# A gated recurrence with a feed-forward part: eight time steps per pass instead of four, six split weights streamed from DRAM

## What was changed

A window has 8 steps, so there are 16 windows and 512 columns. A product's output tile of 128 x 512 fp32 fills one PSUM bank, four banks serve all eight products in turn, and the hand-over between engines goes by tiles instead of halves. Six fp32 weights (w_r, w_z, cond, key, gate, value) are split once, stored to DRAM, and loaded again in every pass, tile by tile, into two SBUF buffers as the tiles of the product before come free; w_h and the fp16 weights stay. The matmuls of the products between step products are cut into smaller pieces.

```diff
-STEPS = 4
+STEPS = 8
 WINDOWS = T // STEPS
 N = STEPS * B
-        wt = {n: sb("w_" + n, [P, 2, KT, D], F32R) for n in W32}
-        wt |= {n: sb("w_" + n, [P, 2, KT, D], F16) for n in W16}
+        kept_split = {n: nc.dram_tensor("kept_" + n, (P, KT, 2 * D), F32, kind="Internal").ap() for n in STREAMED}
+        homes = [sb(f"home{i}", [P, KT, 2, D], F32R) for i in range(3)]
+        wt = {n: sb("w_" + n, [P, 2, KT, D], F16) for n in W16}
-        ps_even = [psum(f"ps_even{h}", [P, HALF, N]) for h in range(2)]
-        ps_odd = [psum(f"ps_odd{h}", [P, HALF, N]) for h in range(2)]
+        ps = [psum(f"ps{m}", [P, N]) for m in range(KT)]
...
+            def load_split(name, home, j):
+                sp.dma_start(homes[home][:, j].rearrange("p c d -> p (c d)").bitcast(F32), kept_split[name][:, j])\
+                    .then_inc(home_in[home][j], 16)
...
+            def window(g, proj=True, first=False):
+                q = g - 1
+                reset_update(g, 0)
+                attn(q)
+                hidden_proj(g)
+                candidate(g, 0)
+                cond(q, 0, every, first=first)
+                cond(q, 1, front, first=first)
+                reset_update(g, 1)
+                cond(q, 1, back, first=first)
+                cond(q, 2, front, first=first)
+                candidate(g, 1)
+                cond(q, 2, back, first=first)
+                cond(q, 3, every, first=first)
+                reset_update(g, 2)
+                key(q, 0, every, first)
+                candidate(g, 2)
+                key(q, 1, every, first)
+                key(q, 2, front, first)
+                reset_update(g, 3)
+                key(q, 2, back, first)
+                key(q, 3, front, first)
+                candidate(g, 3)
+                key(q, 3, back, first)
+                gate(q, 0, every, first=first)
+                reset_update(g, 4)
...
+                value(q, 2, every, first)
+                candidate(g, 6)
+                value(q, 3, every, first)
+                reset_update(g, 7)
+                if proj:
+                    reset_proj(g + 1, every)
+                candidate(g, 7)
+                if proj:
+                    update_proj(g + 1, every)
...
+                new_state(g, 0)
+                take_cond(q, 0)
+                mix_key(q, 0)
+                reset(g, 1)
+                lo_xk(q, 0)
+                update(g, 1)
+                take_cond(q, 1)
+                mix_key(q, 1)
+                new_state(g, 1)
+                lo_xk(q, 1)
+                take_cond(q, 2)
+                mix_key(q, 2)
+                take_cond(q, 3)
+                mix_key(q, 3)
+                reset(g, 2)
+                lo_xk(q, 2)
+                update(g, 2)
+                lo_xk(q, 3)
+                mix_gate(q, 0)
+                mix_gate(q, 1)
+                new_state(g, 2)
```

More of the change, by code:

```diff
@@ L28 @@
 AX_X = mybir.AxisListType.X
-RMAX = bass.bass_isa.ReduceOp.max
 P = 128
@@ L205, in staged @@
         def staged(eng, name):
[L207 to L218, removed]
+            eng.wait_ge(stage_in[SLOT_OF[name]], 16 * (len(occupants(name)) + 1))
+            return stages[SLOT_OF[name]]
         def low_done(eng, name):
@@ L228, in weights_split, with cols_of, rows_of, half_of @@
             low_done(eng, name)
+        def cols_of(home):
+            return lambda wp, k, m: home[:, k, wp, m * P:(m + 1) * P]
+        def rows_of(home):
+            view = home.rearrange("p m c (k n) -> p m c k n", k=KT)
+            return lambda wp, k, m: view[:, m, wp, k]
+        def half_of(name, wp):
+            home = homes[HOME[name]]
+            if name in BY_COLS:
+                return home[:, :, wp]
+            return home[:, :, wp].rearrange("p m (k n) -> p k m n", k=KT)
+        def as_split(name, a):
+            return a if name in BY_COLS else a.rearrange("p k (m n) -> p k m n", m=KT)
+        def loads(name, q):
+            return 3 * q + {"cond": -1, "key": -1, "gate": 0, "value": 0, "rproj": 1, "zproj": 1}[name]
         block = ctx.enter_context(nc.Block())
@@ L270, in _ @@
-            with sp.Fori(1, WINDOWS - 1) as g:
+            load_weight("c_z")
+            for m in range(KT):
+                load_raw(0, m)
+            load_weight("w_z")
+            load_weight("c_h")
+            load_weight("w_h")
+            load_weight("c_r")
+            load_weight("w_r")
+            load_weight("u_r")
+            for m in range(KT):
+                sp.wait_ge(x_ready, tiles(0, m))
+                load_raw(1, m)
+            load_weight("u_z")
+            load_weight("u_h")
@@ L271, in _ @@
+            window(1, first=True)
+            with sp.Fori(2, WINDOWS - 1) as g:
                 window(g)
             window(WINDOWS - 1, proj=False)
-            window(WINDOWS, gru=False, proj=False)
-            for h in range(2):
-                sp.wait_ge(out_stored[h], 16 * WINDOWS)
+            window(WINDOWS, gru=False, proj=False, last=True)
+            for m in range(KT):
+                sp.wait_ge(out_stored[m], 16 * WINDOWS)
         @block.tensor
         def _(pe):
[L280 to L287, removed]
@@ L289, in step_product, with passes @@
-            def step_product(ps, w, data, done):
+            def passes(ps_tile, w, data, k, m, first, last, **group):
+                pe.matmul(ps_tile, w(0, k, m), data[:, 0, k], start=first, stop=False, **group)
+                pe.matmul(ps_tile, w(0, k, m), data[:, 1, k], start=False, stop=False, **group)
+                return pe.matmul(ps_tile, w(1, k, m), data[:, 0, k], start=False, stop=last, **group)
+            def step_product(ps_step, w, data, done):
                 for m in range(KT):
@@ L312, in candidate, with by_rows @@
                 pe.wait_ge(rh_ready, products(g, s))
[L313 to L318, removed]
+                step_product(ps_c, "u_h", rh_parts, c_acc)
+            def by_rows(name, w, data, m, ks):
+                for k in ks:
+                    mm = passes(ps[m][:, :], w, data, k, m, k == 0, k == KT - 1)
+                if ks[-1] == KT - 1:
@@ L392, in reset_proj, with hidden_proj @@
+                    by_rows("attn", lambda wp, k, n: wt["attn"][:, wp, k, n * P:(n + 1) * P], hist, m, range(KT))
+            def hidden_proj(g, setup=False):
+                for m in range(KT):
+                    if setup:
+                        pe.wait_ge(taken["zproj"], tiles(g, m))
+                    else:
+                        pe.wait_ge(taken["attn"], tiles(g - 1, m))
+                    by_rows("hproj", rows_of(homes[HOME["w_h"]]), x_parts, m, range(KT))
             def reset_proj(g, ms, setup=False):
@@ L402, in update_proj @@
+                    by_rows("rproj", rows_of(homes[HOME["w_r"]]), x_parts, m, range(KT))
             def update_proj(g, ms, setup=False):
                 for m in ms:
-                    if m % HALF == 0 and not setup:
-                        pe.wait_ge(taken["value"], halves(g - 1, m // HALF))
-                    if m % HALF == 0 and setup:
-                        wait(pe, taken["hproj"], halves(g, m // HALF))
-                    by_rows("zproj", ps_odd, "w_z", parts(x_parts), m)
-            def window(g, gru=True, proj=True, first=False):
-                every = range(KT)
+                    if not setup:
+                        pe.wait_ge(taken["rproj"], tiles(g, m))
+                        arrived("zproj", HOME["w_z"], m, g - 2)
+                    elif g > 0:
+                        pe.wait_ge(taken["rproj"], tiles(g, m))
@@ new lines, in update_proj, with cond @@
+                    by_rows("zproj", rows_of(homes[HOME["w_z"]]), x_parts, m, range(KT))
+            def cond(q, m, ks, gru=True, first=False):
+                if ks[0] == 0:
+                    if m == 0:
+                        pe.wait_ge(xs_ready, tiles(q, KT - 1))
+                    if gru:
+                        pe.wait_ge(taken["hproj"], tiles(q + 1, m))
+                    else:
+                        pe.wait_ge(taken["attn"], tiles(q, m))
+                    if not first:
+                        arrived("cond", HOME["cond"], m, q, not gru)
+                by_rows("cond", rows_of(homes[HOME["cond"]]), a_parts, m, ks)
@@ new lines, in key @@
+            def key(q, k, ms, first=False, last=False):
+                if ms[0] == 0:
+                    pe.wait_ge(xk_ready, tiles(q, k))
+                    if not first:
+                        arrived("key", HOME["key"], k, q, last)
+                for m in ms:
+                    if k == 0:
+                        pe.wait_ge(taken["cond"], tiles(q, m))
+                    mm = passes(ps[m][:, :], cols_of(homes[HOME["key"]]), b_parts, k, m, k == 0, k == KT - 1)
+                    if k == KT - 1:
+                        mm.then_inc(acc["key"], 1)
+                if k < KT - 1 and ms[-1] == KT - 1:
+                    mm.then_inc(key_used, 1)
@@ new lines, in gate @@
```

(352 more changed lines are left out.)

818 lines of the change are left out of this document (369 added, 449 removed).

## What the kernel has to compute

```python
# GRU, 128 steps in order (xz, xr, xh = x @ W_z, W_r, W for all steps; vz, vr, vh from cond)
z = sigmoid(xz_t + h @ U_z + vz);  r = sigmoid(xr_t + h @ U_r + vr)
hh = tanh(xh_t + (r * h) @ U + vh);  h = (1 - z) * h + z * hh
# the rest, for all steps
x = x + cumsum(h_all @ W_attn.T + bias)              # the running sum is folded into W_attn
ys = cond / sqrt(512);  d = rsqrt((ys * ys) @ (weight * weight) + eps)
y = ((x * ys) @ weight) * d
xk = mu_k * y + (1 - mu_k) * y_prev;  xr = mu_r * y + (1 - mu_r) * y_prev
x = x + sigmoid(xr @ W_r.T) * (square(relu(xk @ W_k.T)) @ W_v.T)
```

## Where the time went without the edit

| what | value |
|---|---|
| time, median of 3 runs (lowest to highest) | 2135.92 us (2135.48 to 2136.03) |
| span of the profiled execution | 2136.2 us |
| mean granted TensorE clock | 0.985 |
| busy: TensorE / weight loads / VectorE / ScalarE / GpSimd | 2035.7 / 2000.0 / 1363.1 / 624.5 / 501.2 us |
| matmuls | 24616 |
| HBM read / written | 48.38 / 16.78 MB |
| TensorE idle, released by the state's last write on VectorE | 58.3 us in 35 waits, the longest 18.8 us |

### One profiled run, no edit

One profiled execution on the slowest core, in us unless ns is written; L12 is line 12 of the kernel. 1 busy time (PEld: TensorE's weight loads), 2 busy tenths in 40 slices (PEclk: granted clock), 3 DMA queues, 4 the chain that ended last, 5 costly groups with the idle time before them and its releaser, 6 DMA issues.

```text
span 2136.2 us, 56691 instructions
## 1 busy us (share of the span) xinstructions
PE 2035.7 (95%) x24616; PEld 2000.0 (94%) x24616; DVE 1363.1 (64%) x2629; ACT 624.5 (29%) x1277; POOL 501.2 (23%) x492
## 2 busy tenths in 40 slices
PE   6669999999999999999999999999999999999997
PEld 6669999999999999999999999999999999999996
DVE  2776666666666666666666666666666666666664
ACT  2332323322223322223322223322232332222332
POOL 1322222212222221222221222221222221222221
PEclk9789999999999999999999999999999999999998
DMA  5200000000000000000000000000000000000000
GB/s 219 80 11 31 31 29 21 18 20 29 29 29 29 10 20 29 29 29 29 10 20 29 29 29 29 10 27 22 29 29 29 20 19 20 29 29 29 29 2 30
DMA packets 29984, 65.61 MB, mean 31 GB/s; under 512 B 3457, under 2 KB 3585, under 8 KB 28162
## 3 DMA queue, kind: packets, MB, share of 16 engines
q1 hardware_dynamic: 29954, 65.17, 8.9%
HBM read 48.38 MB, written 16.78 MB: 31 GB/s over the span
## 4 chain that ended last, share of the span: by engine, by line
PE 76%; DVE 16%; issue 4%; ACT 3%; POOL 1%; DMA 0%; DVEq 0%; SPq 0%; POOLq 0%; ACTq 0%
PE ps_even L284 30%; PE ps_odd L284 26%; PE ps_r L295 6%; PE ps_c L295 4%; PE ps_z L295 4%; DVE scratch L862 3%; PE ps_r L296 3%; DVE hist L816 2%; PE ps_c L296 2%; DVE work L775 2%; PE ps_z L296 2%; DVE hist L818 2%; DVE x_parts L840 1%; DVE b_parts L840 1%; DVE work L778 1%
## 5 line engine op out<-in xcount | busy, mean ns | idle before, releaser
L726 POOL TENSOR_TENSOR work<-work 128x256 f32<-128x256 f32 x127 | 94.1, 741 | 1265.5 <-ACT work L522 1258.1
L522 ACT ACTIVATE work<-work 128x256 f32<-128x256 f32 x254 | 106.0, 417 | 713.9 <-DVE work L778 713.9
L295 PE MATMUL ps_r<-hist,w_u_r 128*128 128x128 f16 x2032 | 194.6, 222 | 58.3 <-DVE hist L818 58.3
L295 PEld LDWEIGHTS ps_r<-hist,w_u_r 128*128 128x128 f16 x2032 | 175.7, 99 | 69.1 <-DVE hist L818 61.2
L284 PE MATMUL ps_even<-x_parts,w_w_r 128*128 128x256 f32 x1536 | 196.0, 288 | 16.5 <-POOL x_parts L718 9.7
L284 PEld LDWEIGHTS ps_even<-x_parts,w_w_r 128*128 128x128 f32 x1536 | 190.3, 196 | 16.9 <-POOL x_parts L718 9.9
L284 PE MATMUL ps_odd<-b_parts,w_key 128*128 128x256 f32 x1536 | 201.3, 288 | 3.1 <-DVE b_parts L840 3.1
L284 PE MATMUL ps_even<-x_parts,w_gate 128*128 128x256 f32 x1536 | 196.6, 284 | 0.0
L284 PE MATMUL ps_odd<-a_parts,w_value 128*128 128x256 f32 x1536 | 196.5, 284 | 0.0
L284 PE MATMUL ps_odd<-x_parts,w_w_z 128*128 128x256 f32 x1536 | 193.8, 286 | 0.0
L295 PE MATMUL ps_c<-rh_parts,w_u_h 128*128 128x128 f16 x2032 | 191.1, 221 | 2.6 <-DVE rh_parts L792 2.6
(11 more groups left out here) (120 smaller groups left out, 3924.6 us busy)
## 6 DMA issues: line engine op xcount, KB each, us to landing
scratch<-x SPq DMA_DIRECT2D x128, 256.0 KB, 3.0
out<-scratch SPq DMA_DIRECT2D x64, 256.0 KB, 2.0
scratch<-raw_c_z SPq DMA_DIRECT2D x1, 1024.0 KB, 7.5
stage_ab<-raw_w_z SPq DMA_DIRECT2D x1, 1024.0 KB, 9.6
scratch<-raw_c_h SPq DMA_DIRECT2D x1, 1024.0 KB, 11.6
stage_ab<-raw_w_h SPq DMA_DIRECT2D x1, 1024.0 KB, 13.5
stage_ab<-raw_c_r SPq DMA_DIRECT2D x1, 1024.0 KB, 4.7
scratch<-raw_u_r SPq DMA_DIRECT2D x1, 1024.0 KB, 6.9
```

The lines of the kernel that those rows point to most:

```text
L295: pe.matmul(ps[:, :, m], wt[w][:, 0, k, rows], data(slice(0, 2), k), start=k == 0, stop=False)
L522: act.activation(buf, buf, ACT.Sigmoid).then_inc(done, 1)
L726: pool.tensor_tensor(kept, zg, state, ALU.mult).then_inc(zh_done, 1)
```

## Forecast, written ahead of the run

TensorE was taken to bound the steady state: 116 us of work plus about 7 of waits make a 123 us pass. 15 x 123 - 21 + 245 = 2069 us; predicted 2070 us, range 2000 to 2135.

## Timing with the edit

The edit cost 4.1% of the run time.

The kernel with the change takes 2224.4 us (median, 2216.7 to 2233.8), the kernel before 2136.0 us: a ratio of 1.041, with a 95% interval of 1.038 to 1.044. It is slower by 88 us. (The spans in the profile are of one execution each.)

The account below looks back on a forecast made before the run.

Parts of the forecast that it names:

- Streaming stays behind TensorE: In each pass: streaming 12 MB of weights should stay behind TensorE's work.
- What lies outside the passes: Outside the full passes: 176 us in the kernel before, estimated at 245 us with the change.
- TensorE's work in a pass: Eight steps' matmuls: 8 x 10.4 + 24 x 1.37 = 116 us of TensorE instead of 125.
- the 12 ns: Between fp32 (121 ns) and fp16 (109) matmuls: weight load that 512 columns should cover, giving about 216 ns each.
- this possibility: In each matmul: if the 12 ns are a fixed cost, TensorE needs 120 us a pass, filling part of the waits.
- The waits: Steps beside cond, key and first gate tiles: VectorE's queue makes TensorE wait 1 to 2.5 us each, about 7 a pass.
- the thin stretch: Behind the candidate's product: 3.9 us of work, once 2.6, where the state's chain alone takes 3.2 us.
- The other side: Ending slower: VectorE's queue holds up every step, a pass takes 129 us, about 2160 us in all; chance of slower 0.15.

## Afterwards

### Why the prediction was wrong

The forecast was 2070 us, 66 less than before; the kernel took 2224 us, 88 more.

**The main cause.** Eight time steps cost 133.0 us in the steady state instead of 127.2. TensorE's own work for them fell by about 4 us (125 to 121.3), but its waits grew from 2.0 to 11.7 us, of which 2.2 us is TensorE running at 1.2 GHz behind a wait (in the steady passes of the kernel before the granted clock was 1.00). Each step brings the same elementwise work as before, but the stretches of matmuls between step products are shorter (2.8 and 4.2 us around key and gate, where 4.4 and 4.5 stood): VectorE reaches the recurrence's operations after the feed-forward part's elementwise work (mixes of a step with the one before it) queued ahead of them, and in one place GpSimd's squares hold up VectorE. Shown: with VectorE's and ScalarE's queues reordered around two steps the kernel took 2164.5 us, with the squares moved to ScalarE alone 2191.2 us, and with both 2125.6 us, 99 us less than the change as made and 0.5% under the kernel before. These two edits touch neither the eight steps per pass, nor the streaming, nor the matmuls. They were not tried on the kernel before, which has 30.1 us of such waits in its 30 steady passes; so this shows what holds up the kernel after, and not which of the two kernels is better when both are tuned.

**Streaming stays behind TensorE.** Right. With all loads of weights in the passes left out the kernel still took 2210.9 us; no wait of TensorE names a weight's landing.

**What lies outside the passes.** It was put at 245 us. By the trace it is 2219.1 - 15 x 133.0 + (133.0 - 109.8) = 247 us, with a first pass that is 5 us longer than the others. Right in sum; its parts were not measured one by one.

**TensorE's work in a pass, put at 116 us.** This term was mis-sized: it is 121.3 us. The step that failed was to read the 12 ns between an fp32 and an fp16 matmul at 256 columns as weight load that a wider matmul would cover. At 512 columns the gap is 17 ns: 229 ns for an fp32 matmul, 212 for an fp16 one. A product takes 10.98 us instead of 10.4, 4.1 us a pass for seven; the fp16 product gives 0.2 us back, and the remaining 1.4 us are the starts of the smaller pieces, whose second matmul comes after 0.31 us where the later ones come after 0.23. The loads of weights from DRAM are not the reason: without them the product took 10.99 us. What the 12 to 17 ns are stays open. The forecast named this possibility, with 120 us of work, and let it shrink the waits; by these numbers it hardly can, since the 12 matmuls ahead of a wait of 2 us take only 0.2 us longer. The Trainium skill, page "TensorE: Matmul & The Clock Gate", section "Wait — 56ns, not 53.3ns?", gives 215.7 ns between matmuls of 512 columns at the full clock; the fp16 product here agrees within 4 ns, the fp32 ones are 13 ns slower.

**The waits, put at 7 us a pass.** The forecast had VectorE's queue make TensorE wait beside cond, key and the first gate tiles. Mechanism and place were right in the main, the size was not: 11.7 us. Around key and the first gate tile the pass loses 8.2 us (4.6 in the key tiles and in step 3's products, 0.7 in two pieces beside them, 2.9 ahead of and in step 4); beside cond it is 0.4 us. Of the 8.2, about 2.2 us is the clock at 1.2 GHz after a wait (granted 0.50 from 1031 to 1033 us), which the forecast left out, as it left out that GpSimd stretches VectorE's operations from 0.42 to 1.2 us; the waits alone, 6 us, are near its 7. Two places were not in its count: 1.5 us ahead of the last step, where 2.85 us of matmuls stand against a state chain that the forecast put at 3.2 us and that takes 3.7 there (the forecast named the thin stretch, but no wait there), and 1.6 us at the loop's end, whose cause stays open (TensorE waits there for nothing that the profile names; the queue that brings instructions moved 169 packets in the whole run instead of 24).

GpSimd's part could be read from the kernel before: once in each of its passes the squares (L710) stretch the state's last write, and TensorE waits 1.0 us.

```profile
1053.30 1.14 DVE L818 TENSOR_TENSOR hist<-work,hist 128x256 f16<-128x256 f32 x1
```

```profile
1053.07 2.27 POOL L710 TENSOR_TENSOR scratch<-scratch 128x512 f32<-128x512 f32 x2
```

**The sum.** 5.3 us of work and 4.7 us of waits a pass, times 15, are 150 us: the whole way from 2069 to the span of 2219 us. Either alone would have given about 2140 to 2150 us, no gain over the kernel before. The other side was foreseen at 129 us a pass and 2160 us, with a chance of 0.15: the right mechanism, too cheap.

### What to carry to other kernels

When work is regrouped into larger passes around a serial chain, count for each link of the chain how many matmuls stand behind it, and walk VectorE's queue in order up to the operation that the chain needs; four of eight products stood around two of eight steps here, and the other six steps went short. A queue's order is cheap to change: chain first, and elementwise work into the chain's own gaps, gave 60 us without moving a matmul. A per-matmul cost seen at one width should be measured at the other before it is counted as hidden.

### What the runs showed of the hardware

- The gap between fp32 and fp16 matmuls did not hide under more columns: 12 ns at 256 columns (121 and 109), 17 ns at 512 (229 and 212).
- 83 GB/s of weight loads beside TensorE (184.6 MB in 2219 us) cost about 0.6% (2224.4 against 2210.9 us), or about 0.9 us of each pass's 133, most of it at the loop's end, where TensorE waits for nothing that the profile names.
- Some pauses of 1.9 to 2.2 us were followed by a stretch at 1.2 GHz (granted 0.50), others were not; over 13 passes these stretches add up to 58 us, so the pauses cost 2.2 us a pass more than themselves. Where the pauses were taken out, step 3's and step 4's products went back from 3.27 and 3.43 to 2.73 us.
- Beside GpSimd's squares four VectorE operations took 1.18, 1.15, 1.01 and 1.36 us; with the squares on ScalarE they took 0.42, 0.42, 0.29 and 0.42.
- The kernel before repeats within 0.15% (2136.3 to 2139.2 us beside the experiments); with the change the times spread over 0.8% (2216.7 to 2233.8). The fastest run has the highest mean granted clock (0.976), the slowest the lowest (0.969), and the two between share 0.972. An estimate from these: 0.007 less of full clock over 2225 us is 31 us at 1.2 GHz and so about 16 us lost, close to the spread of 17. What decides which pause is followed by the slow clock was not tried.
